# Which engine normalises the gathered target rows of a message-passing layer

## The edit

The target rows are normalised by VectorE, in one run of eight calls with the source rows, and no longer by ScalarE. Before it writes an `hg` tile, VectorE waits for the transposes that last read it, where ScalarE waited before. The bias column of the target rows is no longer worked out, TensorE's transposes wait for one semaphore instead of two, and ScalarE's node rows wait for the bias columns themselves.

```diff
-        nb0 = ring("nb0", [P, 3 * J])
+        nb0 = ring("nb0", [P, 2 * J])
...
                     wait(dve, a_nnorm, 2 * i - 2)
-                    v.scalar_tensor_tensor(out=nb0[k2][:, :], in0=st0[k2][:, J:4 * J, MEAN_OF], scalar=-1.0,
-                                           in1=rs0[k2][:, J:4 * J], op0=ALU.mult, op1=ALU.mult).then_inc(a_nb, 1)
-                    for j in range(J):
+                    v.scalar_tensor_tensor(out=nb0[k2][:, :], in0=st0[k2][:, 2 * J:4 * J, MEAN_OF], scalar=-1.0,
+                                           in1=rs0[k2][:, 2 * J:4 * J], op0=ALU.mult, op1=ALU.mult).then_inc(a_nb, 1)
+                    wait(dve, a_tr, i - 1)
+                    for j in range(2 * J):
                         row = xg[k][:, j * D:(j + 1) * D]
-                        last = v.tensor_scalar(row, row, st0[k2][:, j, MEAN_OF:MEAN_OF + 1], rs0[k2][:, j:j + 1],
+                        to = row if j < J else hg[k2][:, (j - J) * D:(j - J + 1) * D]
+                        last = v.tensor_scalar(to, row, st0[k2][:, j, MEAN_OF:MEAN_OF + 1], rs0[k2][:, j:j + 1],
                                                ALU.subtract, ALU.mult)
                     last.then_inc(a_norm, 1)
...
                 def node_normalise(i, k, d):
                     k4 = 2 * (k % 2) + d
+                    wait(act, a_nb, i + 1)
                     wait(act, a_ntr, 2 * i + d - 3)
-                    normalise(hn[k4], xn[2 * k + d], k, J + J * d).then_inc(a_nnorm, 1)
+                    for j in range(J):
+                        row, m = slice(j * D, (j + 1) * D), J * d + j
+                        last = s.activation(hn[k4][:, row], xn[2 * k + d][:, row], ACT.Identity,
+                                            bias=nb0[k % 2][:, m:m + 1], scale=rs0[k % 2][:, 2 * J + m:2 * J + m + 1])
+                    last.then_inc(a_nnorm, 1)
...
                     if there(i):
-                        wait(act, a_nb, i + 1)
-                        wait(act, a_tr, i - 1)
-                        normalise(hg[k2], xg[k][:, G:2 * G], k, 0).then_inc(a_dnorm, 1)
                         node_normalise(i, k, 0)
...
                         wait(pe, a_norm, i + 1)
-                        wait(pe, a_dnorm, i + 1)
                         wait(pe, a_ntn, 2 * i)
```

More of the change, by code:

```diff
@@ L651, in gnn_kernel @@
         a_st, a_sd, a_rs, a_nb = (sem("a_" + n) for n in ("st", "sd", "rs", "nb"))
-        a_norm, a_dnorm = sem("a_norm"), sem("a_dnorm")
+        a_norm = sem("a_norm")
         a_relu = sem("a_relu")
```

## What the kernel has to compute

```python
h = maximum(layernorm(x), 0)
msg = relu(concat([h[src], h[dst], w]) @ W1 + b1) @ W2 + b2
agg = where(deg > 0, segment_max(msg, dst), 0)
x = x + relu(concat([h, agg]) @ U1 + c1) @ U2 + c2          # stage 1
h = maximum(layernorm(x), 0)
hw = h @ W
agg = segment_sum(hw[src'] * norm, dst') + bias             # edges and self loops, stage 2
a = where(agg >= 0, agg, 0.01 * agg)
y = (a - mean(a, 0)) * rsqrt(var(a, 0) + eps) * gamma + beta
x = x + y                                                   # stage 3
```

## Where the time went without the edit

| what | value |
|---|---|
| time, median of 3 (lowest, highest) | 1584.18 us (1577.07, 1584.21) |
| profiled execution: time, span | 1587.09 us, 1585.5 us |
| granted TensorE clock, mean | 0.833 |
| busy over the span: PE, PEld, DVE | 72%, 45%, 60% |
| busy over the span: ACT, POOL | 59%, 65% |
| 300 to 700 us: PE, DVE, ACT, POOL busy | 340.06, 274.04, 312.63, 282.56 us of 400 |
| 300 to 700 us: granted clock, DMA share | 0.90, 0.57 |

### One profiled run, no edit

The page is one execution under the profiler, slowest core; times in us unless marked ns, Lnnn a source line. Parts: engine busy times, 40 slices in busy tenths (PEclk is TensorE's granted clock), DMA queues, the critical chain, the costliest instruction groups (busy, mean ns, idle before and its releaser), DMA issues. The chain is left out here.

```text
span 1585.5 us, 25153 instructions
## 1 busy us (share of the span) xinstructions
PE 1135.8 (72%) x4920; PEld 718.8 (45%) x4920; DVE 958.2 (60%) x2375; ACT 943.0 (59%) x1963; POOL 1027.9 (65%) x1041
## 2 busy tenths in 40 slices
PE   1398888888888888888888368888898555444440
PEld 0255445454554545544544245555566333333330
DVE  3486676676676676676675347888898632232320
ACT  0487777787777777777777435555555444333330
POOL 2657677677677767767763476777886166666665
PEclk9999989989989989989989779999999755555555
DMA  2354554564555565565563389999997699998761
GB/s 70 110 171 158 183 188 160 178 201 161 180 199 167 177 201 170 172 205 172 173 193 122 141 282 332 366 369 377 366 347 226 243 403 405 369 349 306 234 215 41
DMA packets 202023, 359.93 MB, mean 227 GB/s; under 512 B 36188, under 2 KB 40479, under 8 KB 201977
## 3 DMA queue, kind: packets, MB, share of 16 engines
q1 hardware_dynamic: 117603, 209.61, 37.8%
q10 hardware_dynamic: 53014, 93.32, 15.8%
q0 software_dynamic: 31360, 56.51, 12.9%
HBM read 209.56 MB, written 157.51 MB: 232 GB/s over the span
## 5 line engine op out<-in xcount | busy, mean ns | idle before, releaser
L302 POOL DMA_INDIRECT xg<-in_x,get_idx x392 | 397.4, 1014 | 155.0 <-issue 110.7
L684 POOL DMA_INDIRECT h_d<-he,put_idx x196 | 194.3, 991 | 155.0 <-DMA h_d<-h1n 105.8
L1102 POOL DMA_INDIRECT xg<-h_d,get_idx x196 | 233.7, 1192 | 84.6 <-issue 73.4
L1329 POOL DMA_INDIRECT out_x<-hn,put_idx x196 | 190.8, 974 | 133.2 <-issue 96.9
L922 ACT ACTIVATE hn<-xn,nb,rs 128x128 f32<-128x128 f32 x392 | 160.5, 485 | 0.0
L893 ACT ACTIVATE h1n<-x1n,nb,rs 128x128 f32<-128x128 f32 x392 | 155.5, 481 | 1.7 <-DVE nb L768 1.7
L1401 DVE TENSOR_TENSOR hn<-bank,xg 128x512 f32<-128x512 f32 x49 | 33.9, 691 | 190.0 <-DMA out_x<-hn,put_idx 186.4
L1044 PE MATMUL bank<-ident,xg 128*128 128x128 f32 x196 | 50.7, 408 | 129.4 <-ACT hg L922 117.7
L1270 PE MATMUL bank<-ident,xg 128*128 128x128 f32 x392 | 82.6, 294 | 75.7 <-ACT xg L1217 75.7
L1032 PE MATMUL bank<-tn,u1a 128*128 128x512 f32 x196 | 127.0, 782 | 0.0
L1234 ACT ACTIVATE hn<-bank,biasc 128x512 f32<-128x512 f32 x98 | 67.3, 687 | 87.4 <-PE bank L1283 87.4
(11 more groups left out here) (206 smaller groups left out, 2724.9 us busy)
## 6 DMA issues: line engine op xcount, KB each, us to landing
xn<-in_x SPq DMA_DIRECT2D x98, 256.0 KB, 4.1
x_d<-x1n SPq DMA_DIRECT2D x98, 256.0 KB
h_d<-h1n ACTq DMA_DIRECT2D x98, 256.0 KB, 2.4
h1n<-h_d SPq DMA_DIRECT2D x98, 256.0 KB, 5.8
out_x<-zn ACTq DMA_DIRECT2D x98, 256.0 KB, 6.3
act_d<-zn ACTq DMA_DIRECT2D x72, 256.0 KB, 5.0
keepb<-pen_d SPq DMA_DIRECT2D x49, 256.0 KB, 5.5
xe_d<-xe SPq DMA_DIRECT2D x49, 256.0 KB, 4.4
```

The source lines that it names most:

```text
L302: g.indirect_dma_start(out=xg[k][:, j * D:(j + 1) * D], out_offset=None, in_=x[:, :], in_offset=bass.IndirectOffsetOnAxis(ap=get_idx[k][:, ...
L684: g.indirect_dma_start(out=h_d[:, :], in_=he[k][:, j * D:(j + 1) * D], out_offset=bass.IndirectOffsetOnAxis(ap=put_idx[k][:, j:j + 1], axi ...
L1102: g.indirect_dma_start(out=xg[k][:, j * D:(j + 1) * D], out_offset=None, in_=h_d[:, :], in_offset=bass.IndirectOffsetOnAxis(ap=get_idx[k][ ...
L1329: g.indirect_dma_start(out=out[:, :], in_=hn[k][:, j * D:(j + 1) * D], out_offset=bass.IndirectOffsetOnAxis(ap=put_idx[k][:, j:j + 1], axi ...
```

## Timing with the edit

New time over old: 0.9673, so faster.

| | before | after |
|---|---|---|
| median (lowest, highest) | 1583.1 us (1577.07 to 1584.21) | 1530.44 us (1528.47 to 1531.42) |
| profiled span | 1585.5 us | 1528.5 us |
| 300 to 700 us: PE, DVE, ACT, POOL busy | 340.06, 274.04, 312.63, 282.56 us | 347.62, 304.62, 291.52, 309.45 us |
| 300 to 700 us: granted clock | 0.90 | 0.93 |
| median step of the message stage | 17.2 us | 16.1 us |

The ratio of after to before is 0.9673, with a 95% interval of 0.9646 to 0.97. The step is worked out from the timelines: the time from the first scatter of one step to the first of the next, over the message stage. In the profiled executions the first gather of the second stage starts at 914.1 us before and at 861.6 us after, so 52.5 of the 57.0 us by which the spans differ come from the message stage.

A forecast was written before the change was run, and what follows sets the result against it. The prediction took GpSimd's twelve indirect transfers to bound the message step at 15.7 to 15.8 us, down from 17.2: 1.45 us times 48 steps, 70 us, other stages unchanged, giving 1514 us, range 1496 to 1545.

The forecast's parts named there:

- 2.8 us a step off TensorE's chain: Message stage: TensorE goes from the update, over at about 519.75, straight to its transposes, not at 522.57 us.
- a step of 14.7 us: Message stage: what TensorE alone would allow, about 14.7 us a step, were GpSimd not the limit.
- the 1.64 us less on ScalarE: Message stage: four activations taken from ScalarE, so it reaches the relu after the transposes 1.63 us earlier, or 2.2 us.
- TensorE waits next to nothing for that relu: After the transposes: ScalarE has the relu ready about when TensorE's node products end; the 0.70 us wait goes.
- VectorE's four calls: Added normalising calls, 1.1 us a step, falling into VectorE's 1.60 us wait before the edge add, so adds start unchanged.
- The way to the other side: Longer VectorE run comes before edge add, node adds and scan: 1.1 us times 49 steps, 1638 us; slower 0.03.
- 15.75 us a step: GpSimd's message step: twelve transfers at 1.0 us plus 0.3 us issue, 15.6 us, with 0.1 to 0.2 us for semaphores.
- the forecast 70: Message stage gain in us: 17.2 less 15.75 is 1.45 us a step, times 48 steps.

## Review

### Why the prediction was right, and where its sum was off

**The outcome and its main cause.** The kernel went from 1583.1 to 1530.44 us, ratio 0.9673. Before, TensorE stood still in each of the 49 message steps until ScalarE, behind its stores and the message bias, had normalised the target rows, and everything behind ran late: GpSimd waited 105.8 us in all for the node rows that ScalarE stores, ahead of its scatters. Behind the change it no longer waits for them in the steady state (0.3 us from 300 to 700 us, against 40.2), its twelve indirect transfers a step run without a break, and they now set the time. Leaving one of the twelve out brought 55 us in the kernel after (1475.76 us) and 2 to 3 us in the kernel before (1581.31 us).

**TensorE's wait for ScalarE's target rows is gone, but its holes are not.** The prediction took 2.8 us a step off TensorE's chain and let GpSimd keep most of it back. In the timeline after, the transposes start right behind the last update product in some steps; in others they still wait, but now for a late gather by way of VectorE: 22.1 us in 18 waits where there were 62.2 us in 24. A second wait has appeared ahead of the update products, 28.4 us in 15 waits, for a relu that ScalarE reaches only after statistics of the late gathers. In all TensorE was idle for 52 of 400 us, against 60 before. The prediction also held that TensorE alone would allow a step of 14.7 us. That was not put to the test: with one scatter less the step was 14.9 us, and GpSimd's eleven transfers with their issue make just that.

**ScalarE's relief carries about half of the gain.** The prediction had named both, the wait that goes and the 1.64 us less on ScalarE, without parting them. With four activations put back in the old place and nobody waiting for them the kernel took 1558.15 us: about half of the gain was gone, since TensorE then waited for ScalarE's relu behind the transposes (58.1 us in 24 waits). So target rows that are ready early bring only half by themselves; for the whole gain ScalarE has to be free when they are transposed, and in the kernel after TensorE waits next to nothing for that relu (1.2 us), as forecast. What the relief would bring with target rows that come late was not measured.

**VectorE's four calls cost little or nothing, but not for the reason given.** The prediction put them into VectorE's wait for TensorE's update ahead of the edge add. That wait, 37.6 us in 23 steps before, is gone in the kernel after, and gone as well with the target rows not normalised by anyone. That kernel took 1526.37 us, and its interval overlaps that of the kernel after. The way to the other side, calls that come in front of the adds and cost 1.1 us a step, didn't happen, because VectorE now has 85.3 us of waits for gathers in 400 us (100.0 with nobody normalising the target rows): the calls displace time in which it would have waited anyway.

**GpSimd as the new limit: right, but its step was put too short.** Twelve transfers at 1.0 us with 0.3 us of issue and a little for semaphores were to make 15.75 us a step. Measured were 16.1 us, which is what eight gathers at 1.066 us, four scatters at 0.998 and twelve times 0.3 us add up to. The length of a gather is the term that was mis-sized, and it took 48 times 0.35, some 17 us, of the forecast 70; the measured gain is 53. The time lies within the range, 16 us above the forecast 1514. The prediction took the transfers' mean from a kernel in which GpSimd had a wait, and missed what that wait hid. The scan of VectorE, 1.27 us, fell into it: there one gather in the whole steady state started within a scan, and the scatters that did so started in its last 0.4 us. With GpSimd issuing without a break, 43 gathers did, each of them ending 0.80 to 0.85 us behind the end of the scan, 19.9 us longer in sum than 1.00 us each. Two runs bear it out. Without the scan the kernel took 1508.07 us, with the gathers' mean at 1.007 us (1.066 with it, from 300 to 700 us) and the median step at 15.7 us, which is the predicted one; the gathers took 20.6 us less in all, and the kernel 22.4. With 1.1 us of statistics, which read one tensor, in place of the scan it took 1510.7 us, with the same short gathers. So it isn't the rate of the transfers, nor VectorE's busy time.

By the Trainium skill, SBUF — State Buffer, "SBUF: two separate sides", VectorE and GpSimd share a pair of ports as an exclusive lock, and a VectorE instruction with two SBUF inputs holds it against a GpSimd operation that reads SBUF. In this kernel the scan reads its keep row and the messages, both in SBUF, and a gather takes its row numbers from there. The traces agree with that rule as far as GpSimd is held: the gathers that start within a scan end only 0.80 to 0.85 us behind it, and those under way when it starts go through at 1.00 us. They don't show the lock from the other side: in the kernel after 37 scans started while a transfer of GpSimd was under way, and they took 1.27 to 1.28 us, no longer than the others. That the second SBUF input is the cause is not shown by a run of its own.

### What to carry to other kernels

An engine's wait in a steady step can be hiding contention. Where a change will remove it, look at what runs on the other engines in that stretch, and don't carry the transfers' mean over unchanged. When one dependency in a ring of engines is cut, work out the next limit by counting the issue slots of each engine, as here twelve times 1.3 us, and not from the length of the hole (2.8 us), of which only 1.1 us a step came through. And when work moves between engines, ask of the new place and the relieved one separately: here half of the gain hung on the relieved one.

### What the runs showed of the hardware

- A gather issued by GpSimd that starts more than 0.05 us into VectorE's 128x512 f32 scan over two SBUF tensors ended 0.80 to 0.85 us behind the scan (43 of 43 in the kernel after), so that one that started 0.10 to 0.15 us into it took 1.93 to 1.98 us and not 1.00. Transfers that started up to 1 us ahead of a scan took 0.98 to 1.01 us, and the scan, 1.27 us, was no longer for them.
- Transfers that started within an add of 0.69 us with one input in PSUM and one in SBUF took at most 1.01 us (40 in the kernel after).
- VectorE's normalising calls over 128 columns, eight a step, and statistics over 256 columns held no gather up for long: with the scan left out, none of 344 gathers was over 1.2 us.
- TensorE's granted clock in the message stage rose from 0.90 to 0.93, a mixture of its two levels of 1.2 and 2.4 GHz, while TensorE's idle time fell from 60 to 52 us of 400. The four transposes of the gathered sources took 1.11 us behind a 2.84 us hole and 0.66 us where they followed the update at once. Over the run the node products went from 782 ns to 627, and the update products, which now stand behind a wait of up to 3.2 us, from 288 ns to 324.
